# DLRM tower on Trainium2: Gram products for one batch row each in column tiles, the dense part laid out transposed, the last gathers regrouped

## The diff under test

Three parts. The Gram product of a chunk is made for one batch row at a time: 32 columns are loaded and 27 stream, and row j of four writes partitions 32j to 32j+31, column tile j, so only wanted blocks are made, and each of ScalarE and VectorE copies half a chunk in one instruction of 128 partitions. The dense input comes transposed from the host, so it is loaded as `x_T`, and `turn_dense` goes; `x_hi` and `x_lo` are made later, in stage 2. Each gather of the last group holds 16 features for 8 rows instead of 8 for 16, and the second half of the group is taken by quarters: the fourth gather is turned into a `late` bank, copied by itself, and chunk 15 is made in pieces of 4, 2 and 2 products of four rows.

```diff
-LOOK_ORDER = [("dense",)] + [("group", c) for c in AFTER_TABLE.values()]
+LOOK_ORDER = [("group", c) for c in AFTER_TABLE.values()]
...
-                    sp.dma_start(x_rows[:, :, :], dense.rearrange("(t p) d -> p t d", p=P)).then_inc(x_in, 16)
+                    sp.dma_start(x_T[:, :], dense).then_inc(x_in, 16)
...
-            def turn_dense():
-                pe.wait_ge(ident_ready, 2)
-                pe.wait_ge(x_in, 16)
-                bank = look_bank(("dense",))
-                for t in range(TILES):
-                    last = pe.transpose(bank[:, t * P:(t + 1) * P], x_rows[:, t, :], ident[:, :])
-                last.then_inc(look_full, 1)
...
+                    if half and k:
+                        bank = late_bank(("rows", 3))
                     last = pe.transpose(bank[:, k * P:(k + 1) * P],
                                         e_rows[:, (NCK - 1) % GROUPS_AHEAD, 2 * half + k, :], ident[:, :])
-                last.then_inc(look_full, 1)
+                    if half or k:
+                        last.then_inc(look_full, 1)
...
                 for q in quads:
-                    b = n * UNIT + q * QUADS
-                    last = pe.matmul(gram[0:ROWS_OUT, n % 2, q, 0:QUADS * NG_COL],
-                                     eT_flat[:, b * SLOTS:b * SLOTS + ROWS_OUT],
-                                     eT[:, b:b + QUADS, 0:NG_COL], start=True, stop=True)
+                    for j in range(QUADS):
+                        b = n * UNIT + q * QUADS + j
+                        last = pe.matmul(gram[j * SLOTS:(j + 1) * SLOTS, n % 2, q, 0:NG_COL], eT[:, b, :],
+                                         eT[:, b, 0:NG_COL], start=True, stop=True)
                 last.then_inc(gram_full, 1)
...
-        def dots_copy(copy, t, c, j, a=0, b=CHUNK_Q):
-
-            n = t * NCH + c
-            rows = slice(32 * j, min(32 * j + 32, ROWS_OUT))
-            q0 = c * CHUNK_Q
-            return copy(dots[rows, t % 2, :, q0 + a:q0 + b],
-                        gram[rows, n % 2, a:b, j * NG_COL:(j + 1) * NG_COL].rearrange("f q g -> f g q"))
+        def dots_copy(copy, n, half):
+
+            t, c = divmod(n, NCH)
+            a, b = half * CHUNK_Q // 2, (half + 1) * CHUNK_Q // 2
+            return copy(dots[:, t % 2, :, c * CHUNK_Q + a:c * CHUNK_Q + b],
+                        gram[:, n % 2, a:b, 0:NG_COL].rearrange("f q g -> f g q"))
...
                 if i == 2:
-                    wait_look_full(act, ("dense",))
-                    bank = look[:, LOOK["dense",] % 2, :]
-                    copy(eT[:, :, 0], bank)
-                    copy(x_hi[:, :], bank).then_inc(x_hi_ready, 1)
+                    act.wait_ge(x_in, 16)
+                    copy(eT[:, :, 0], x_T[:, :]).then_inc(x_ready, 1)
...
             w_split(2)
+            copy(x_hi[:, :], x_T[:, :]).then_inc(x_hi_ready, 1)
             dots_chunk(3)
...
+                    copy(eT[:, b:b + UNIT // 4, 1:1 + NG], bank[:, 0]).then_inc(look_act, 1)
+                    act.wait_ge(look_full, LOOK["group", c] + 2)
+                    copy(eT[:, b + UNIT // 4:b + UNIT // 2, 1:1 + NG], late[:, LATE["rows", 3] % 2, P:2 * P].rearrange(
+                        "d (f b) -> d b f", f=NG)).then_inc(look_act, 1)
...
             gram_chunk(15, range(CHUNK_Q // 2))
-            gram_chunk(15, range(CHUNK_Q // 2, CHUNK_Q))
+            gram_chunk(15, range(4, 6))
+            gram_chunk(15, range(6, 8))
```

More of the change, by code:

```diff
@@ L480, in gram_chunk @@
                     wait_late_done(pe, ("table", NOH - 1))
-                    wait_look_done(pe, ("dense",))
+                    pe.wait_ge(x_ready, 1)
                     pe.wait_ge(pads_ready, 1)
-                wait_look_done(pe, ("group", max(n, FIRST // GROUP - 1) if quads[0] == 0 else n + 1))
+                if quads[0] <= CHUNK_Q // 2:
+                    wait_look_done(pe, ("group", max(n, FIRST // GROUP - 1) if quads[0] == 0 else n + 1))
+                else:
+                    pe.wait_ge(look_act, LOOK_ACT.index(("group", n + 1)) + 2)
                 if n >= 2:
@@ L514, in layer1_dense @@
                 if h == 0:
+                    pe.wait_ge(x_hi_ready, 1)
+                    pe.wait_ge(x_lo_ready, 1)
                     pe.wait_ge(w_hi, K1)
@@ L838, in dots_chunk @@
                 act.wait_ge(gram_full, n + 1)
[L839 to L848, removed]
+                dots_copy(copy, n, 0).then_inc(dots_act, 1)
             def wrapped_band():
@@ L865, in last_group @@
                 c = NCK - 1 + half
+                b = (NCK - 1) * UNIT + half * (UNIT // 2)
+                bank = look[:, LOOK["group", c] % 2, 0:2 * P].rearrange("d (k f b) -> d k b f", k=2, f=NG)
                 wait_look_full(act, ("group", c))
-                b = (NCK - 1) * UNIT + half * (UNIT // 2)
-                copy(eT[:, b:b + UNIT // 2, 1:1 + NG],
-                     look[:, LOOK["group", c] % 2, 0:2 * P].rearrange("d (f b) -> d b f", f=NG)).then_inc(look_act, 1)
+                if half == 0:
+                    copy(eT[:, b:b + UNIT // 2, 1:1 + NG].rearrange("d (k b) f -> d k b f", k=2), bank).then_inc(look_act, 1)
+                else:
+                    copy(eT[:, b:b + UNIT // 4, 1:1 + NG], bank[:, 0]).then_inc(look_act, 1)
+                    act.wait_ge(look_full, LOOK["group", c] + 2)
+                    copy(eT[:, b + UNIT // 4:b + UNIT // 2, 1:1 + NG], late[:, LATE["rows", 3] % 2, P:2 * P].rearrange(
+                        "d (f b) -> d b f", f=NG)).then_inc(look_act, 1)
             def turn_hi(t):
@@ L952, in _ @@
             h1_rows_split(2, slice(0, N1))
-            last_dots()
+            dots_chunk(15)
             flat_half()
@@ L1004, in _ @@
                     dve.tensor_tensor(idx[:, FIRST:], idx_parts[:, 0, :], idx_parts[:, 1, :], ALU.add).then_inc(idx_ready, 1)
[L1005 to L1008, removed]
             dve.memset(b2_rows[:, :].bitcast(F32), 0.0).then_inc(bias_zero, 1)
@@ L1018, in dots_chunk @@
             def dots_chunk(n):
[L1019 to L1022, removed]
+                dve.wait_ge(gram_full, n + 1 if n < NCK - 1 else NCK + 2)
+                dots_copy(copy, n, 1).then_inc(dots_dve, 1)
             def w_split(k):
@@ L1040, in flip_tile @@
                 copy(band_part(t, WRAP_AT, CUT - 1, WRAP), wrapped_pairs()).then_inc(band_ready, 1)
-            def last_dots(half):
-                a, b = half * CHUNK_Q // 2, (half + 1) * CHUNK_Q // 2
-                dve.wait_ge(gram_full, NCK + half)
-                dots_copy(copy, TILES - 1, NCH - 1, 2, a, b)
-                last = dots_copy(copy, TILES - 1, NCH - 1, 3, a, b)
-                if half:
-                    last.then_inc(dots_dve, 1)
             def flip_last_tile():
@@ L1118, in _ @@
             w_split(2)
+            dve.wait_ge(x_hi_ready, 1)
+            dve.tensor_tensor(x_lo[:, :], x_T[:, :], x_hi[:, :].bitcast(F32), ALU.subtract).then_inc(x_lo_ready, 1)
             dots_chunk(3)
@@ L1183 @@
     order, starts = np.array(order), np.array(starts)
-    order[:, -GROUP:] = ids[last:, GATHERED].reshape(2, UNIT // 2, 2, NG // 2).transpose(3, 1, 0, 2).reshape(P, GROUP)
-    starts[:, -GROUP:] = np.broadcast_to(bases.reshape(2, NG // 2).T[:, None, None, :],
-                                         (NG // 2, UNIT // 2, 2, 2)).reshape(P, GROUP)
+    order[:, -GROUP:] = ids[last:, GATHERED].reshape(GROUP, UNIT // GROUP, NG).transpose(2, 1, 0).reshape(P, GROUP)
+    starts[:, -GROUP:] = np.broadcast_to(bases[:, None, None], (NG, UNIT // GROUP, GROUP)).reshape(P, GROUP)
     arrays = {
-        "dense": np.ascontiguousarray(inputs["r_dense_features"]),
+        "dense": np.ascontiguousarray(np.asarray(inputs["r_dense_features"]).T),
         "ids_rows_first": np.ascontiguousarray(ids[:P, GATHERED]),
```

12 lines of the change are left out of this document (5 added, 7 removed).

## The computation

```python
e = jnp.stack([tbl_f[ids[:, f]] for f in range(26)], axis=1)     # 512 x 26 x 128
combined = jnp.concatenate([dense[:, None, :], e], axis=1)       # 512 x 27 x 128
interactions = jnp.einsum('bfd,bgd->bfg', combined, combined)    # a 27 x 27 Gram matrix a row
z = jnp.concatenate([dense, interactions[:, iu, ju]], axis=1)    # the 351 pairs above the diagonal
h = jnp.concatenate([z, dense], axis=1)                          # 607 numbers
h = jnp.maximum(h @ W_top1 + b_top1, 0.0)                        # 512
h = jnp.maximum(h @ W_top2 + b_top2, 0.0)                        # 256
y = h @ W_top3                                                   # 1
```

## Baseline

| | us |
|---|---|
| three timed runs | 111.11, 109.45, 108.78; median 109.45 |
| the profiled execution | 108.32 |
| its span | 106.6 |
| TensorE busy (streams) | 100.6 (94%) |
| TensorE loading weights | 89.6 (84%) |
| VectorE busy | 78.9 (74%) |
| ScalarE busy | 74.2 (70%) |
| GpSimd busy | 68.6 (64%) |

### One profiled run, no edit

How to read it: one execution, slowest core, us unless ns; L and a number is a source line. 1 busy time by engine, 2 the same in 40 slices (tenths; PEclk the granted TensorE clock), 3 DMA queues, 4 the chain that set the end, 5 groups by cost and what they waited for, 6 DMA issues and landing times.

```text
span 106.6 us, 1918 instructions
## 1 busy us (share of the span) xinstructions
PE 100.6 (94%) x666; PEld 89.6 (84%) x666; DVE 78.9 (74%) x185; ACT 74.2 (70%) x130; POOL 68.6 (64%) x72
## 2 busy tenths in 40 slices
PE   3969999999999999999899999999999999999991
PEld 3946787777888787878899999999999998999980
DVE  4679999989998997997067899596724954059461
ACT  3466999999999999997678667648626354384340
POOL 3477778778777877777777777777777777100000
PEclk9999999999999999999999999999999999999999
DMA  1879998986488189942210121122211111100000
GB/s 29 265 269 392 356 376 296 315 249 209 123 280 310 58 310 309 372 132 65 63 51 25 49 62 43 49 60 62 55 51 49 49 49 54 51 0 3 0 0 1
DMA packets 7237, 14.76 MB, mean 139 GB/s; under 512 B 1947, under 2 KB 2620, under 8 KB 7228
## 3 DMA queue, kind: packets, MB, share of 16 engines
q1 hardware_dynamic: 4892, 10.18, 27.3%
q0 software_dynamic: 2048, 4.20, 13.5%
q10 hardware_dynamic: 288, 0.27, 0.8%
HBM read 14.64 MB, written 0.00 MB: 137 GB/s over the span
## 4 chain that ended last, share of the span: by engine, by line
PE 74%; ACT 13%; DMA 7%; issue 2%; SPq 1%; DVE 0%; ACTq 0%; DVEq 0%
PE gram L489 27%; PE late L454 12%; PE late L455 11%; DMA table<-in_tbl 7%; PE late L588 5%; ACT eT L758 5%; PE look L465 5%; ACT table_hi L758 4%; PE late L536 4%; ACT distance L774 3%; ACT onehot L778 1%; PE look L498 1%; SPq L324 1%; PE gram L630 1%; PE late L522 0%
## 5 line engine op out<-in xcount | busy, mean ns | idle before, releaser
L380 POOL DMA_INDIRECT e_rows<-in_gathered,idx x48 | 49.6, 1033 | 14.6 <-issue 14.3
L454 PE MATMUL late<-onehot,table_hi 128*128 128x512 f32 x84 | 33.9, 404 | 1.6 <-DVE onehot L974 1.0
L455 PE MATMUL late<-onehot,table_lo 128*128 128x512 f32 x84 | 32.9, 392 | 0.0
L489 PE MATMUL gram<-eT 128*128 128x108 f32 x256 | 30.7, 275 | 0.3 <-ACT eT L758 0.3
L974 DVE TENSOR_SCALAR onehot<-ids,row_of_partition 128x512 fp32r<-128x512 int32 x69 | 29.8, 482 | 0.8 <-DMA ids<-in_ids_bcast 0.8
L489 PEld LDWEIGHTS gram<-eT 128*128 128x128 f32 x256 | 29.6, 192 | 0.7 <-ACT eT L758 0.5
L368 POOL DMA_INDIRECT e_rows<-in_gathered,idx_first x16 | 18.1, 1133 | 7.1 <-issue 4.6
L454 PEld LDWEIGHTS late<-onehot,table_hi 128*128 128x128 f32 x84 | 15.8, 188 | 7.2 <-issue 2.9
L736 DVE COPY dots<-gram 32x216 f32<-32x216 f32 (+1 forms) x34 | 12.6, 371 | 12.4 <-PE gram L489 11.8
L758 ACT ACTIVATE dots<-gram 32x216 f32<-32x216 f32 (+1 forms) x34 | 11.2, 330 | 12.3 <-PE gram L489 12.1
L455 PEld LDWEIGHTS late<-onehot,table_lo 128*128 128x128 f32 x84 | 15.8, 188 | 3.0
(11 more groups left out here) (112 smaller groups left out, 107.7 us busy)
## 6 DMA issues: line engine op xcount, KB each, us to landing
table<-in_tbl SPq DMA_DIRECT2D x7, 512.0 KB, 3.7
ids<-in_ids_bcast SPq DMA_DIRECT2D x10, 256.0 KB, 5.2
w_raw<-in_w SPq DMA_DIRECT2D x7, 256.0 KB
table<-in_tbl SPq DMA_DIRECT2D x2, 640.0 KB, 4.5
e_rows<-in_gathered,idx POOLq DMA_INDIRECT x48, 2.5
table<-in_tbl SPq DMA_DIRECT2D x1, 256.0 KB, 2.9
table<-in_tbl ACTq DMA_DIRECT2D x1, 256.0 KB, 5.0
e_rows<-in_gathered,idx_first POOLq DMA_INDIRECT x16, 4.4
```

Of the source, the lines that this page charges most:

```text
L380: pool.indirect_dma_start(out=e_rows[:, c % GROUPS_AHEAD, k, :], out_offset=None, in_=gathered[:, :], in_offset=bass.IndirectOffsetOnAxis( ...
L454: pe.matmul(bank, table_hi[0:KP, i % 2, c, :], hot, start=c == 0, stop=False)
L455: last = pe.matmul(bank, table_lo[0:KP, i % 2, c, :], hot, start=False, stop=c == CHUNKS[i] - 1)
L489: last = pe.matmul(gram[0:ROWS_OUT, n % 2, q, 0:QUADS * NG_COL], eT_flat[:, b * SLOTS:b * SLOTS + ROWS_OUT], eT[:, b:b + QUADS, 0:NG_COL], ...
```

## A guess before measuring

TensorE was taken to bound the kernel, only 0.4 to 1.1 us ahead of the gather queue. Dense products' start 94.0 + tail 11.0 + 1.72 around the span = 106.7 us; half the larger profile-to-timed gap made 107.2, range 105.3 to 112.4.

## Measured

New time over old: 0.990, so faster.

The changed kernel takes 108.02 us (median of 15 runs, 107.1 to 109.83), the kernel before 109.1 (108.16 to 111.11). The ratio is 0.990, 95% interval 0.986 to 0.993: faster by 1.0%, inside the range that was forecast (105.3 to 112.4), 0.8 us above the number, and less than the 2% that the prediction took as its limit for "same".

What follows compares the result with a forecast made beforehand.

Steps and rivals of the forecast that it cites:

- The second bound: GpSimd's gather queue, left alone by the change, would end last if TensorE were faster; TensorE bounds by only 0.4 to 1.1 us.
- The time of a four: Gram products of four batch rows: 0.221 us before, 0.11 us after, taken as two column tiles side by side on average.
- The rival with tiles one behind another: Gram products of different column tiles don't overlap, 0.22 us or more a four, plus drains: slower, 111.8 us; chance 0.14.
- The estimate from the 60 cycles a matmul: Gram products: about 60 cycles each however few columns, 25 ns, so eight in line would need 0.20 us, hardly less than now.
- Drains at changes of mode: TensorE going between whole-array work and column tiles: up to 0.16 us, or nothing, at each of 26 changes.
- Start of the dense products: L588, behind chunk 15, starts at 94.0 us, 1.6 us earlier than before.
- The clock: Rival: granted clock falls from 2.4 to 1.2 GHz in TensorE's pauses, layer 1 of tile 2 doubles: 109.0 us; chance 0.12.
- Copies: Out of the Gram banks, one 128x108 copy replaces two, bounds 0.25 and 0.77 us; gain at the end counted at nothing.
- dense part: Four transpositions, a wait and a ScalarE copy go: Gram stage 0.7 us earlier, counting only where TensorE stays the bound.
- quarters: Last group's second half, on the last gather's path: halves would cost 0.34 us more, by a longer copy and two more fours.
- a cost of each instruction in the queue: Rival: small Gram instructions each cost a queue place, 0.44 us a four: 140 us, or 126 at half the excess; chance 0.12.
- A half of the gap to the median: Whole kernel: half of the larger gap between profiled execution and timed runs (0.5 to 1.1 us) added, 106.7 to 107.2 us.

Runs made afterwards that it cites:

- experiment 9: Changed kernel with layer 2 of tile 1 moved from behind chunk 15 to before the wait for group 14: ratio 0.973, 106.8 us.
- the halves: Changed kernel with the last group in halves, 8 features for 16 rows a gather, instead of quarters: ratio 0.971, then 0.989 in a second sitting.
- the fill: Changed kernel with nine idle products before TensorE waits for group 14: ratio 0.978, 108.16 us.
- experiment 1: Changed kernel with the old product of four batch rows and old copies in all 16 chunks, dense part and quarters kept: ratio 1.001, 109.75 us.

## Review

### Why the prediction was right, and where its sizes were off

*The second bound.* Right, and it carried the forecast. The end follows the last landing, as the table shows, and leaving four gathers out brought the changed kernel from 0.983 to 0.990 of before down to 0.935, and before itself down by only 0.6%. Before's 0.7 us is more than nothing; that some executions have a later queue, by more than the 0.4 to 1.1 us that TensorE has in hand, would explain it, but its own runs don't show it. That the profiled changed kernel began its last gather at 89.88, near the forecast's 90.16, was luck: a second profile of it has 92.10.

*The time of a four.* Forecast 0.11 us, with bounds from 0.055 to 0.885. In chunk 14 the 64 records last 0.68 us on the chain, 0.085 us a four, so the tiles do run side by side. The rival with tiles one behind another would have needed 0.22. The estimate from the 60 cycles a matmul of the Trainium skill, TensorEngine Tiling, Instruction Overhead, 0.20 us for eight in line, does not hold by the same row for products that go to different column tiles. The three chunks in a row at 51.95 us take 2.94 us, 0.98 each, so the pace of a long run is lower, and the forecast's 0.9 us a chunk lies between. The argument on the way there was weaker than its result: it called the load of a transposition (141 ns against 192) one of half the amount, but the earlier trace rows give 128x128 in float32 for both, so that row says nothing of how a load's time goes with its columns. The 32-column load itself lasts 118 ns.

*Drains at changes of mode.* Forecast up to 0.16 us. In the kernel of experiment 9 the second turning product before chunk 14 starts at 91.17 and the first Gram stream at 91.37, 0.20 us later against 0.11 between such neighbours before. On the way out the next whole-array product starts 0.12 us behind the last Gram stream, and the one after it 0.16 behind that, against 0.11 and 0.11 before; the chain shows the same in the four hidden rows turned in 0.58 us instead of 0.44. So about 0.1 us is paid on the way in and 0.05 to 0.1 on the way out, and the Trainium skill's rule in TensorEngine Tiling, Key Properties, that a change of mode drains TensorE, agrees with the trace.

*Start of the dense products.* Forecast 94.0 on the chain's scale, from 92.56 for the landing: 1.44 us behind it. The traces give 1.1 to 1.3 with the clock held, and 2.35 and 2.18 in the two profiles of the changed kernel. From there to the end the forecast has 11.0 us and the traces 11.2, the way out of the tiles being in it. The forecast's total, 12.4 us from landing to end, lies within the table's 12.3 to 12.5 with the clock held: two small misses that cancel.

*The clock.* This is the term that was mis-sized. I gave it as a rival with a chance of 0.12, all or nothing, at 2.3 us. By the prediction's own sign, a granted clock under 1.00 between 55 and 95 us, that rival came true in both profiles of the changed kernel, at another price. It fell at 88.6 and at 89.5 us there; in the profiles of the halves it held there and fell earlier, where it did not reach the end. Its price at the wrong place is 1.0 us on the end (4.25 against 2.79 for the twelve products, less 0.4 of slack), and it should have stood in the sum as a share of executions. The granted clock over the whole span is on record for every timed run: 0.92 to 0.98 in all fifteen of the changed kernel, so it fell in each. How much of it fell says little of the time (107.6 to 108.6 us in the three runs at 0.984, 107.1 to 109.8 in the seven at 0.952 or less), and where it fell is not on record. So it can explain the 0.5 us between the 1.6 us of the profile's sum and the 1.1 us measured, but that isn't shown; the fill that held the clock at the end did not beat the changed kernel clearly.

*Copies, dense part, quarters.* The copies of dots at 267 ns met the lower bound, and those of 8 rows took 0.28 and 0.29 us where 0.28 was forecast. The dense part was given 0.7 us where TensorE is the bound; experiment 1 leaves room for 0.3, so that term was too large. The quarters were given 0.34 us; the traces say 0.1 to 0.2. The fetching of instructions had a place only in a rival, as a cost of each instruction in the queue; that packets stop TensorE and hold up landings was in no term.

*A half of the gap to the median.* I added 0.5 us to the profile's sum for timed runs. Before's median over 15 runs is 109.1, 0.8 above its profile, and the changed kernel's is 0.4 above its own.

### What to carry to other kernels

Before costing a shorter instruction on the engine that bounds, find the queue that would bound next, take its last landing, and add the work that must follow it: here that sum held to 0.1 us from the landing on where the clock held, and to 0.8 us in all, while the time saved in fourteen of sixteen chunks before it counted for nothing by itself. Time freed ahead of such a landing is worth only what can be moved into it; in the profile of experiment 9 the clock also held behind it. A product cut in many small ones needs to be counted as instructions too: their packets bring stops of their own, and a packet that falls on the last gather costs as much as the clock.

### What the runs showed of the hardware that was not expected

Products in four column tiles follow each other every 11 ns on the chain (64 records in 0.68 us) where whole-array products with a load each need 111. TensorE can run out of instructions: stops of 0.6 to 1.8 us, all before instructions 256 or a multiple of it apart, each ended 1.3 to 1.6 us behind a packet of 16 KB. Gathers that land over 3.1 us after their start, where 2.5 is usual, all but one come 1.0 to 1.3 us behind such a packet. The granted clock does not fall after every such pause: in one profile of the changed kernel it fell at 57.9 us behind a stop of 1.51 us, in the other it held past pauses of 0.65 and 1.73 us until 65.6, and with four gathers left out it was 1.00 throughout, with stops of 1.17, 1.52 and 1.14 us in it. And GpSimd's queue of 64 gathers, with nearly no wait for another engine in it, began its last gather 2.2 us apart in two executions of one kernel.
